# A graph layer on one core: which source tiles are picked by columns, how many in a round, and when their numbers are loaded

## The diff under test

One tile (the fourth) of every third group, 62 tiles in all, is picked by columns in place of five whole groups (20 tiles). A tile is picked within three rounds, 22 columns a round on ScalarE and 21 on VectorE. VectorE loads the numbers ahead of the head sums and computes the addresses behind the head sums and behind the weighing; the copies stay at the end of the round. ScalarE loads eight numbers between its two halves of the selection and the rest behind the copy of the features, and its copies now come ahead of the exponentials. VectorE's base numbers, four at a time, load at the same place as the column numbers. early_t serves as eight slots of one tile; two products a tile remain, in two successive rounds. EARLY goes from 8 to 9, and GpSimd reads the path number before the last early group.

```diff
-EARLY = 8
+EARLY = 9
-COLS_ACT, COLS_DVE = 8, 8
-LOCALS, LOCAL_FIRST, LOCAL_SETTLE, LOCAL_LEAD = 5, 8, 6, 10
-LOCAL_ROUNDS = GROUP // (COLS_ACT + COLS_DVE)
-PRODUCTS_AT = [LOCAL_FIRST + (i + 1) * LOCAL_ROUNDS + LOCAL_SETTLE for i in range(LOCALS)]
+PICK_ROUNDS, COLS_ACT, COLS_DVE, LOADED = 3, 22, 21, 24
+ON_ACT = PICK_ROUNDS * COLS_ACT
+LOCAL_T = GROUP_TILES - 1
+PICK_FIRST, LOCAL_SETTLE, LOCAL_LEAD, STAGED = 2, 3, 3, 8
+LOCALS = (GROUPS - 2 - PICK_FIRST - PICK_ROUNDS - LOCAL_SETTLE - LOCAL_LEAD) // PICK_ROUNDS + 1
+PRODUCTS_AT = [PICK_FIRST + (i + 1) * PICK_ROUNDS + LOCAL_SETTLE for i in range(LOCALS)]
 LOCAL = [at + LOCAL_LEAD for at in PRODUCTS_AT]
...
@@ GpSimd
+            gather_early(range(EARLY - 1))
+            path = path_of(pool)
+            gather_early(range(EARLY - 1, EARLY))
             pool.wait_ge(l_src, 16)
-            all_tables_stored(pool)
-            path = path_of(pool)
             def windowed(streamed):
+                all_tables_stored(pool)
                 for group in range(EARLY, GROUPS):
-                    if group in LOCAL:
-                        continue
...
-                    for t in range(tiles_of(group)):
+                    for t in range(gathered_tiles(group)):
@@ ScalarE, the loop of windowed
                 for group in range(GROUPS + ADDED - TURNED):
                     if group + TURNED + 2 < GROUPS:
+                        distances(group + TURNED + 2)
+                    picked = columns(group, 0, COLS_ACT // 8 * 4)
+                    if group + TURNED + 2 < GROUPS:
                         make_pick_t(group + TURNED + 2)
                     if group + TURNED + 1 < GROUPS:
                         copy_features(group + TURNED + 1)
+                    picked += columns(group, COLS_ACT // 8 * 4, COLS_ACT)
+                    copy_columns(group, picked)
                     if group < GROUPS:
                         exponentials(group)
-                    copy_columns(group)
@@ VectorE, times_keys
                 if group in LOCAL:
-                    dve.wait_ge(n_kv, 2 * GROUP_TILES * (LOCAL.index(group) + 1))
-                else:
-                    for t in range(n):
-                        dve.wait_ge(*landed(gathered_before(group) + t))
+                    dve.wait_ge(n_kv, 2 * (LOCAL.index(group) + 1))
+                for t in range(gathered_tiles(group)):
+                    dve.wait_ge(*landed(gathered_before(group) + t))
@@ VectorE, the loop of windowed
                     if WEIGHED <= group < GROUPS + WEIGHED:
                         make_pick(group - WEIGHED)
+                    load_bases(group - ADDED)
+                    picked = columns(group)
                     if TURNED <= group < GROUPS + TURNED:
                         sum_heads(group - TURNED)
+                    addresses(picked[:len(picked) // 2])
                     if WEIGHED <= group < GROUPS + WEIGHED:
                         weigh_v(group - WEIGHED)
+                    addresses(picked[len(picked) // 2:])
                     if TURNED <= group < GROUPS + TURNED:
                         clip(group - TURNED)
                     if group >= ADDED:
                         accumulate(group - ADDED)
-                    copy_columns(group)
+                    copy_columns(group, picked)
@@ both engines, new
+            def columns(group):
+                local, round_ = pick_round(group)
+                if local is None:
+                    return []
+                return columns_of(mybir.EngineType.DVE, local, PICK_ROUNDS + round_, 0, len(picked_by_dve(round_)))
+            def addresses(columns):
+                for column in columns:
+                    dve.lower_ap(column)
```

More of the change, by code:

```diff
@@ L104, in gathered_before, with gathered_tiles, pick_round, picked_by_act @@
 def gathered_before(group):
-    return GROUP_TILES * (group - sum(g < group for g in LOCAL))
-def local_round(group):
-    local, round_ = divmod(group - LOCAL_FIRST, LOCAL_ROUNDS)
+    return GROUP_TILES * group - sum(g < group for g in LOCAL)
+def gathered_tiles(group):
+    return tiles_of(group) - (group in LOCAL)
+def pick_round(group):
+    local, round_ = divmod(group - PICK_FIRST, PICK_ROUNDS)
     return (local, round_) if 0 <= local < LOCALS else (None, None)
+def picked_by_act(round_):
+    return range(round_ * COLS_ACT, (round_ + 1) * COLS_ACT)
+def picked_by_dve(round_):
+    return range(ON_ACT + round_ * COLS_DVE, min(P, ON_ACT + (round_ + 1) * COLS_DVE))
 def product_at(group):
-    return [(i, *divmod(group - at, 2)) for i, at in enumerate(PRODUCTS_AT) if 0 <= group - at < 2 * GROUP_TILES]
+    return [(i, group - at) for i, at in enumerate(PRODUCTS_AT) if 0 <= group - at < 2]
 def edges_in(tile):
@@ L165, in build @@
                for step in range(STREAMED_STEPS + 1))
-    assert LOCALS * (COLS_ACT + COLS_DVE) * LOCAL_ROUNDS == LOCALS * GROUP and EARLY <= LOCAL_FIRST
-    assert LOCAL_SETTLE >= TURNED + 2 and max(LOCAL) < GROUPS - 1 and min(LOCAL) >= KV_RING
-    assert LOCAL_LEAD + ADDED < KV_RING and LOCAL_LEAD > 2 * GROUP_TILES and LOCAL_SETTLE + 2 * GROUP_TILES < LOCAL_ROUNDS
+    assert PICK_ROUNDS * (COLS_ACT + COLS_DVE) >= P > PICK_ROUNDS * (COLS_ACT + COLS_DVE) - PICK_ROUNDS
+    assert max(COLS_ACT, COLS_DVE) <= LOADED and STAGED * P == 2 * GROUP
+    assert LOCAL_SETTLE >= TURNED + 1 and LOCAL_LEAD >= 2 and PICK_ROUNDS >= 2 and LOCAL_LEAD + ADDED < KV_RING
+    assert EARLY <= min(LOCAL) and max(LOCAL) < GROUPS - 1
+    assert STAGED * PICK_ROUNDS > 2 * PICK_ROUNDS + LOCAL_SETTLE + 2 * TURNED
     assert EA_RING == REL_RING == QWIN_RING and WINDOW <= P
@@ L208, in build @@
         early_t = sb("early_t", [DIM + 1, 2, GROUP], F32)
-        src_row = sb("src_row", [LOCALS, GROUP], I32)
+        src_row = sb("src_row", [LOCALS, 2 * PICK_ROUNDS * LOADED], I32)
         node_stage = sb("node_stage", [P, RING_TILES, KVQ], F32)
@@ L398, in bases_of, with columns_of, staged @@
                 skip_runtime_bounds_check_because=IN_RANGE)[1]
-        def columns_of(engine, local, first, n):
-            return nc.values_load_multi_w_load_instructions(
-                src_row[local:local + 1, first:first + n], engines=[engine], min_val=0, max_val=N_NODES - 1,
+        def columns_of(engine, local, part, first, n):
+            at = part * LOADED + first
+            nodes = nc.values_load_multi_w_load_instructions(
+                src_row[local:local + 1, at:at + n], engines=[engine], min_val=0, max_val=N_NODES - 1,
                 skip_runtime_bounds_check_because=NODES)[1]
+            return [x_t[:, bass.ds(node, 1)] for node in nodes]
+        def staged(local, first):
+            at = (local % STAGED) * P + first
+            return early_t[:].rearrange("p b e -> p (b e)")[:, at:at + 1]
         def all_tables_stored(eng):
@@ L535, in general @@
                 all_stored()
-            by_path(sp, path, windowed, general)
+            with sp.If(path == GENERAL):
+                general()
+            with sp.Else():
+                with sp.If(path == WINDOWED):
+                    windowed(False)
+                with sp.Else():
+                    windowed(True)
         @block.gpsimd
@@ L559, in room_for, with gather_early @@
                     pool.wait_ge(*landed(gathered - IN_FLIGHT))
+            def gather_early(groups):
+                for group in groups:
+                    for t in range(GROUP_TILES):
+                        room_for(group * GROUP_TILES + t)
+                        gather(kv[:, group, t, 0:DIM], x_rows, group, t, landing_of(group, t))
             pool.wait_ge(l_src_early, 16)
[L562 to L565, removed]
+            gather_early(range(EARLY - 1))
+            path = path_of(pool)
+            gather_early(range(EARLY - 1, EARLY))
             pool.wait_ge(l_src, 16)
-            all_tables_stored(pool)
-            path = path_of(pool)
             def windowed(streamed):
+                all_tables_stored(pool)
                 for group in range(EARLY, GROUPS):
-                    if group in LOCAL:
-                        continue
                     slot = group % KV_RING
@@ L632, in _, with columns, copy_columns, distances @@
             path = path_of(act)
-            def copy_columns(group):
-                local, round_ = local_round(group)
+            def columns(group, first, end):
+                local, round_ = pick_round(group)
+                if local is None:
+                    return []
+                return columns_of(mybir.EngineType.Activation, local, round_, first, end - first)
+            def copy_columns(group, picked):
+                local, round_ = pick_round(group)
                 if local is None:
                     return
[L639 to L643, removed]
+                if local >= STAGED and round_ == 0:
+                    act.wait_ge(n_kv, 2 * (local - STAGED + 1))
+                for row, column in zip(picked_by_act(round_), picked):
```

(63 more changed lines are left out.)

## The computation

```python
Q_h = (x @ Wq + bq).reshape(N, H, D)
K_h = (x @ Wk + bk).reshape(N, H, D)
V_h = (x @ Wv + bv).reshape(N, H, D)
E = (edge_attr @ We + be).reshape(-1, H, D)
score = K_h[src_idx] * Q_h[dst_idx] / sqrt(D) * E
score = exp(clip(score.sum(-1, keepdims=True), -5.0, 5.0))
wV = segment_sum(V_h[src_idx] * score, dst_idx, num_segments=N)
Z = segment_sum(score, dst_idx, num_segments=N)
return layernorm(x + (wV / (Z + 1e-06)).reshape(N, H * D))
```

## Baseline

| | before |
|---|---|
| median time | 982.74 us |
| profiled execution: its time / its span | 984.59 us / 982.8 us |
| TensorE clock granted, mean share of full speed | 0.919 |
| busy: TensorE / VectorE / ScalarE / GpSimd | 733.5 / 754.9 / 586.6 / 724.5 us |
| chain that ended last: GpSimd / issue / DMA / VectorE | 45% / 28% / 12% / 11% |

### One profiled run, no edit

One profiled execution on the slowest core, in us unless ns is written; L12 is line 12 of the kernel. 1 busy time (PEld: TensorE's weight loads), 2 busy tenths in 40 slices (PEclk: granted clock), 3 DMA queues, 4 the chain that ended last, 5 costly groups with the idle time before them and its releaser, 6 DMA issues.

```text
span 982.8 us, 19068 instructions
## 1 busy us (share of the span) xinstructions
PE 733.5 (75%) x3455; PEld 413.8 (42%) x3455; DVE 754.9 (77%) x2903; ACT 586.6 (60%) x2374; POOL 724.5 (74%) x770
## 2 busy tenths in 40 slices
PE   5899877877767777767777877877777777877753
PEld 4755444434334443434434444434343433443433
DVE  4459999987778877779878778978787887565755
ACT  2476777765556665557656655756656675544522
POOL 6667777777777777777777777777777777777772
PEclk9999999999999889997998888998989997889885
DMA  9997556555555555545654555655555555555431
GB/s 216 326 243 201 157 159 157 162 148 142 142 140 154 143 149 151 142 137 141 171 139 139 148 147 143 173 142 143 152 148 143 154 167 141 149 151 160 115 87 47
DMA packets 123535, 151.61 MB, mean 154 GB/s; under 512 B 57490, under 2 KB 91476, under 8 KB 123406
## 3 DMA queue, kind: packets, MB, share of 16 engines
q0 software_dynamic: 36048, 73.31, 29.2%
q1 hardware_dynamic: 87088, 76.15, 27.3%
q10 hardware_dynamic: 272, 0.86, 0.3%
HBM read 140.25 MB, written 9.98 MB: 153 GB/s over the span
## 4 chain that ended last, share of the span: by engine, by line
POOL 45%; issue 28%; DMA 12%; DVE 11%; PE 1%; DVEq 1%; SPq 1%; ACT 0%; POOLq 0%
POOL kv L552 45%; DMA kv<-kv_table,src_idx 9%; DVE ps_last L839 2%; DVE node_stage L806 2%; DVE kq L832 2%; DMA q_table<-node_stage 1%; DVE early_t L950 1%; DVE node_stage L853 1%; DMA w_all<-biases_in 1%; DVEq L401 1%; DVE stats L902 1%; DVE node_stage L898 0%; SPq L445 0%; DVE node_stage L889 0%; DVE acc_t L868 0%
## 5 line engine op out<-in xcount | busy, mean ns | idle before, releaser
L552 POOL DMA_INDIRECT kv<-kv_table,src_idx x730 | 692.4, 948 | 227.4 <-issue 215.2
L668 ACT ACTIVATE ps_last<-clipped 128x32 f32<-128x32 f32 x196 | 39.4, 201 | 290.3 <-DVE clipped L846 282.4
L1109 PE MATMUL ps_eq<-ea,w_all 128*96 128x512 f32 (+1 forms) x262 | 151.7, 663 | 71.3 <-DVE qe_t L814 69.5
L950 DVE COPY early_t<-x_t 97x1 f32 x1280 | 153.5, 154 | 51.6 <-issue 51.6
L1116 PE MATMUL ps_eq<-pick_t,q_win 128*96 128x512 f32 (+1 forms) x262 | 152.7, 668 | 31.9 <-ACT e_t L663 31.1
L643 ACT COPY early_t<-x_t 97x1 f32 x1280 | 136.2, 187 | 53.6 <-issue 53.6
L654 ACT ACTIVATE distance<-rel_bc,neg_part 80x512 bf16<-80x512 bf16 x196 | 139.9, 714 | 0.8 <-issue 0.8
L657 ACT ACTIVATE pick_t<-distance 80x512 f32<-80x512 bf16 x196 | 123.2, 629 | 6.2
L1151 PE MATMUL ps_qe_seg<-node_stage 128*104 128x80 f32 x784 | 95.8, 269 | 31.4 <-DVE acc_t L868 15.6
L1151 PE MATMUL ps_last<-node_stage 128*104 128x80 f32 x780 | 94.5, 268 | 30.2 <-DVE acc_t L868 20.4
L839 DVE TENSOR_REDUCE ps_last<-kq 128x32 f32<-128x384 f32 x196 | 107.3, 547 | 0.1
(11 more groups left out here) (97 smaller groups left out, 781.1 us busy)
## 6 DMA issues: line engine op xcount, KB each, us to landing
ea<-ea_t_in SPq DMA_DIRECT2D x196, 192.0 KB, 2.7
rel_bc<-rel_rows_dram SPq DMA_DIRECT2D x196, 80.0 KB
kv<-kv_table,src_idx POOLq DMA_INDIRECT x730
q_win<-q_table SPq DMA_DIRECT2D x196, 30.0 KB
kv_table<-node_stage SPq DMA_DIRECT2D x5, 576.0 KB, 5.9
x_t<-x_t_in SPq DMA_DIRECT2D x5, 480.0 KB, 14.1
node_stage<-x_rows_in SPq DMA_DIRECT2D x11, 192.0 KB, 3.6
out<-node_stage SPq DMA_DIRECT2D x11, 192.0 KB, 3.0
```

The lines of the kernel that those rows point to most:

```text
L552: pool.indirect_dma_start(rows[0:n, :], None, table, bass.IndirectOffsetOnAxis(ap=src_idx[0:n, tile:tile + 1], axis=0)).then_inc(semaphore ...
L950: last = nc.vector.tensor_copy(early_t[:, local % 2, first + i:first + i + 1], x_t[:, bass.ds(node, 1)])
L1109: nc.tensor.matmul(ps_eq[2 * group % 3][0:DIM, 0:n], w_e, ea[:, slot, 0:n], start=True, stop=True).then_inc(e_e, 1)
```

## A guess before measuring

The prediction took VectorE's rounds as the bound, above GpSimd's floor of 925 us: 186 rounds of 4.5 us (837), 65.6 ahead, 22 and 17.6 behind, about 20 of node steps, 962 us. It predicted 958 us, between 925 and 1002.

## On the chip

Run time went up by 0.95%.

The kernel became 1.0% slower: 992.26 us (median of six runs, 991.03 to 993.26) against 982.53 us, a ratio of 1.0095 with a 95% interval of 1.0082 to 1.0108. The profiled execution took 992.29 us with a span of 990.7 us; the mean granted TensorE clock was 0.953 against 0.919.

What follows compares the result with a forecast made beforehand.

Steps and rivals of the forecast that it cites:

- 46 gathers of 1.25 us, 57 us: On GpSimd, table gathers that go as 62 tiles instead of 20 are picked by columns and one more group is gathered early.
- the floor of 925 us: Whole kernel: the time if GpSimd's gathers stayed the bound, 983 - 57 = 925 us; VectorE was not expected to keep up.
- VectorE's round at 4.5 us: Rounds with columns: 2.71 us without columns, 1.43 of copies, 0.3 exposed, 0.1 for products; 186 rounds make 837 us.
- should fit in a similar round: ScalarE in the rounds with columns: its 22 copies, at 0.09 us, fit a round similar to VectorE's.
- 0.068: VectorE's column copies: 0.068 us each with addresses computed ahead, against 0.114 before, so 21 cost 1.43 us.
- about 20 us of node steps: Streamed node steps, added to the 186 rounds: about 20 us, an estimate.
- 65.6 us: The stretch ahead of the 186 rounds with columns: 65.6 us, taken from the profile before the change.
- 39.6 us: Behind the rounds with columns: eight rounds without columns (22 us) and the last 17.6 us of the span.
- its sum of 962: Whole kernel: rounds of 837 us, what stands ahead and behind, and node steps give 962 us; the prediction then says 958.
- moving the products alone: VectorE's round: moving the products into the ring adds about 0.1 us a round.
- exposed of loads and addresses: VectorE's round: of 1.56 us for numbers and 0.97 us for addresses most hides under other work, 0.3 us stays exposed.
- The way to the slower side: VectorE's rounds: loads and addresses hide less, a round takes 4.75 us, the time is about 1008 us; chance of slower 0.28.

## Review

### Why the prediction was wrong

**The main cause.** ScalarE became the engine that paces the rounds, and it has no slack in them: what interrupts it lengthens the kernel. Its round is 4.40 us: 22 copies at 0.093 us, a fixed part, and 0.27 us idle until the load of the last 14 source numbers into registers ends. With six of its 22 copies left out the kernel fell from 992.3 to 942.1 us; with six of VectorE's 21 left out it fell only to 985.8 us, and VectorE's idle time ahead of the head sums rose from 53 to 119 us. With the load of 14 numbers made one of 16, which takes 1.05 us in place of 1.26, the kernel took 958.3 us, 25 us less than the kernel before the change.

**Right: the gathers.** The forecast was that 46 gathers of 1.25 us, 57 us, leave GpSimd and that another engine then binds above the floor of 925 us. VectorE's waits for gathered rows, 125.6 us before, are gone. The last gather did end 44 us sooner (part of the 57 us went into 23.4 us of waits for free slots); 69.5 us of the span lay behind that gather in place of 17.1.

**Wrong: the engine.** This step failed first. The forecast let VectorE pace the rounds: it priced VectorE's round at 4.5 us and said of ScalarE only that 22 copies of 0.09 us "should fit in a similar round". The copies were priced rightly, 0.093 us, but ScalarE's load, split into 8 and 14 numbers, wasn't priced at all, and its round was never added up. VectorE's copies came at 0.060 us (21 in 1.35 us, less 0.143 us for one, over 20; the forecast had 0.068), and with ScalarE relieved of six copies, where VectorE paces, its median round was 4.22 us, not 4.5. Where in its round ScalarE copies, ahead of the exponentials or behind them, was not varied; as ScalarE hardly waits for another engine, the order alone should not shorten its round, but no run shows it.

**Wrong: the sum.** The engine alone doesn't explain the number: ScalarE's round of 4.40 us is shorter than the 4.5 us of the forecast, and 186 of them make 818 us, not 837. What failed in the sum is what was added to the rounds. The forecast had about 20 us of node steps among them; measured from the timeline of VectorE, the stretch of the 186 rounds took 945.85 - 71.41 = 874.4 us, 4.70 us a round (4.63 before the change, 925.87 - 65.01 over 186), so 56 us came to the 818. Most of that, counted between 100 and 900 us, is in three places: ScalarE's own part of the node steps (12.2 + 2.5 + 1.8 = 16.5 us), its waits for VectorE in them (15.4 us), and pauses among its copies (60.4 us of issue less 170 rounds of 0.27 us, 14.5 us). What makes these pauses wasn't tried. Ahead of the rounds with columns the forecast had 65.6 us, and 71.4 passed: SyncE issued its first loads of query windows at 61.6 us in place of 55.7, and TensorE, which waited for them, then had half its clock for some 4 us. Behind them it had 39.6 us, and 44.9 passed; why stays open. Together that is 36 us more among the rounds, 6 ahead and 5 behind, less 19 for the shorter round: 962 became 990.7. For its sum of 962 the forecast wrote 958 without saying why. The 958.3 us of the kernel with the longer load agree with it by chance: its rounds took 840.6 us with the node steps, where the forecast had 857, and the 10 us that the forecast lacked ahead and behind made up for most of that.

**Wrong: the side.** The forecast of "faster" rested on 962 against 983 us, or 0.11 us a round, as much as the 0.1 us that the sum gives to moving the products alone and less than the 0.3 us that it leaves exposed of loads and addresses. The way to the slower side that it named, loads that leave VectorE dry, was the right kind of cost on the wrong engine.

### What to carry to other kernels

When work is taken from a bound and shared between two engines, add up the round of each of them, with the sequencer's part (register loads, addresses) in it, and compare the larger with the round of the old bound. The engine that is busiest, or that the chain of the page names, need not be the one that paces: here VectorE led in both, and taking work from it won 6 us where taking as many copies from ScalarE won 50. Idle time called "issue" behind a register load need not be that engine's own cost: if what stands ahead of the load waits for another engine, the idle time only passes that wait on, and shortening the engine that shows it gains next to nothing. Try the size of a register load before trimming it to what is used.

### What the runs showed of the hardware that wasn't expected

The time of a register load (a load of source or base numbers from SBUF into an engine's registers) doesn't rise evenly with its numbers. On VectorE 4 numbers took 0.35 us, 8 took 0.60, 20 (in every third round) took 1.35 and 21 took 1.60; on ScalarE 8 took 0.55, 14 took 1.25 and 16 took 1.05. These fit a fixed 0.05 to 0.1 us, 0.25 us for each four numbers and about 0.2 to 0.25 us for each one left over. A load of a single number, the path, took 0.48 us on SyncE and 0.55 on VectorE, more than their loads of four (0.30 and 0.35), which the fit doesn't give; each engine loads it once. How the load does it stays open. The Trainium skill, in "DMA: Bandwidth & Descriptors" under "Latency and other measured facts", gives a floor of about 600 ns for a tensor_load; the 0.35 us of four numbers lie below it, and here the measurement decides.

The instruction behind a load waits until the load is over: in a round with its load from 262.9 us for 1.63 us, VectorE's head sums, the next instruction, began at 264.62 us after 0.63 us of idle time. The Trainium skill, in "Advanced Engine Details and Errata" under "Sequencer Loop", says that other engine instructions can be read and queued while a control instruction executes. It doesn't say there whether a register load is such an instruction; these loads show no sign of that.
